# Router logits taken from eight extra columns of the value and output projections, in an attention and mixture-of-experts layer

### Which function is being tuned?

```python
# x: (32, 256, 128) fp32; 16 heads of 8; 8 experts, top 2, inner size 256
def feature(x, R):
    x = x / sqrt(8)
    return exp(x @ R - 0.5 * sum(x * x, -1))          # per head
q, k, v = heads(x @ Wq.T + bq), heads(x @ Wk.T + bk), heads(x @ Wv.T + bv)
qf, kf = feature(q, R), feature(k, R)
kv = einsum('bhnd,bhne->bhde', kf, v)
out = einsum('bhnd,bhde,bhn->bhne', qf, kv, 1 / (sum(qf, -1) + 1e-8))
x = layernorm(x + out @ Wo.T + bo)
weights, idx = top_k(softmax(x @ router_w.T), 2)
weights /= sum(weights) + 1e-6
y = sum over the two of weight * ((silu(x @ gate_e) * (x @ up_e)) @ w2_e)
x = layernorm(x + y)
```

### What was edited?

Since the layer norm subtracts the mean and scales by one factor per token, the logits are the residual times centred router weights, times that factor. The centred router weights become eight more columns of the value weights (for the part of x), and, multiplied by the output weights, eight more columns of the output weights; biases of both are added by bf16 products. The top 2 are ranked on unscaled logits, and their gaps are scaled before the exponential. The output projection moves to the next turn; ranking and places move to turn c, statistics and row writing to turn d. ScalarE, not VectorE, copies the values out, ahead of the queries' exponential. The squares of the queries stay fp32 and go through one fp32 product. The loop of turns is written out, and the rounding of the experts' weights spreads over eight turns.

```diff
-            straight(0, 4)
-            with eng.Fori(4, EARLY_GROUPS + 2, 2) as i:
...
-            straight(EARLY_GROUPS + 2, GROUPS + 3)
+            straight(0, GROUPS + 3)
...
@@ ScalarE, turn
-                if live(a):
-                    act.wait_ge(ac_sq, 2 * a + 1)
-                    nc.scalar.activation(q_sq_hi[:, :], q_sq[:, :], ACT.Copy).then_inc(ac_q2, 1)
...
+                if live(d):
+                    act.wait_ge(dv_norm, d + 1)
+                    nc.scalar.activation(exp8[:, :, :], gap8_norm[:, :, :], ACT.Exp).then_inc(ac_exp8, 1)
...
                 if live(a):
+                    act.wait_ge(pe_v, a + 1)
...
+                    for m, half in enumerate(v_halves):
+                        st = nc.scalar.activation(v_ext[:, par, 2 * m:2 * m + 2, :],
+                                                  half.rearrange("p (t d) -> p t d", t=2), ACT.Copy)
+                    st.then_inc(ac_v, 1)
                     act.wait_ge(pe_fq, a + 1)
...
-                if live(c):
-                    act.wait_ge(pe_x2T, c + 1)
-                    nc.scalar.activation(x2T[:, :, :], B[6][:, :].rearrange("p (t d) -> p t d", t=GT),
-                                         ACT.Copy).then_inc(ac_x2T, 1)
@@ VectorE, turn: statistics of d first, then
+                    for m, part in enumerate(column_halves(0, DIM)):
+                        st = nc.vector.tensor_tensor(resid[:, par, 2 * m:2 * m + 2, :], part,
+                                                     x_all[:, c * GT + 2 * m:c * GT + 2 * m + 2, :], ALU.add)
+                    st.then_inc(dv_res, 1)
+                    for m, part in enumerate(column_halves(DIM, WIDE)):
+                        st = nc.vector.tensor_tensor(logit[:, 2 * m:2 * m + 2, :], part,
+                                                     v_ext[:, par, 2 * m:2 * m + 2, DIM:WIDE], ALU.add)
+                    st.then_inc(dv_logit, 1)
...
+                    nc.vector.tensor_tensor(gap8_norm[:, :, :], gap8[:, :, :], bc(rstd[:, :], 2, [P, GT, 8]),
+                                            ALU.mult).then_inc(dv_norm, 1)
...
-                    nc.vector.tensor_tensor(q_sq_lo[:, :], q_sq[:, :], q_sq_hi[:, :].bitcast(F32),
-                                            ALU.subtract).then_inc(dv_q2, 1)
...
-                    nc.vector.tensor_tensor(v_tok[:, :, :], B[0][:, :].rearrange("p (t d) -> p t d", t=GT),
-                                            bc(bv_s[:, :], 1, [P, GT, DIM]), ALU.add).then_inc(dv_v, 1)
@@ TensorE, turn
+            def add_bias(half, which):
+                nc.tensor.matmul(half, ones_b[:, :], bias_split[:, which, :, :].rearrange("p t d -> p (t d)"),
+                                 start=True, stop=False, skip_group_check=True)
...
+                if live(c):
+                    pe.wait_ge(ac_attT, c + 1)
...
+                    for half in out_halves:
+                        add_bias(half, O_BIAS)
+                    for t in range(GT):
+                        mm = nc.tensor.matmul(out_halves[t // 2][:, (t % 2) * WIDE:(t % 2 + 1) * WIDE], attnT[:, t, :],
+                                              wo_ext[:, :], start=False, stop=(t % 2 == 1), skip_group_check=True)
+                    mm.then_inc(pe_wo, 1)
...
-                    pe.wait_ge(dv_q2, a + 1)
-                    nc.tensor.matmul(B[1][:, :], neg_half_sum[:, :], q_sq_hi[:, :], start=False, stop=False)
-                    nc.tensor.matmul(B[1][:, :], neg_half_sum[:, :], q_sq_lo[:, :],
-                                     start=False, stop=True).then_inc(pe_fq, 1)
+                    nc.tensor.matmul(B[1][:, :], neg_half_full[:, :], q_sq[:, :], start=False, stop=True).then_inc(pe_fq, 1)
...
+                    for half in v_halves:
+                        add_bias(half, V_BIAS)
+                    for t in range(GT):
+                        mm = nc.tensor.matmul(v_halves[t // 2][:, (t % 2) * WIDE:(t % 2 + 1) * WIDE],
+                                              xT[:, par, t * P:(t + 1) * P], wv_ext[:, :],
+                                              start=False, stop=(t % 2 == 1), skip_group_check=True)
...
-                    for t in range(GT):
-                        mm = nc.tensor.transpose(B[6][:, t * P:(t + 1) * P], rows_now[:, par, t, 0:DIM], ident[:, :])
-                    mm.then_inc(pe_x2T, 1)
...
-                    for t in range(GT):
-                        mm = nc.tensor.matmul(B[7][:, t * EXPERTS:(t + 1) * EXPERTS], x2T[:, t, :], router_s[:, :],
-                                              start=True, stop=True)
-                    mm.then_inc(pe_logit, 1)
```

More of the change, by code:

```diff
@@ L58 @@
 ROW2 = ROW + DIM
+WIDE = DIM + EXPERTS
+V_BIAS, O_BIAS = range(2)
 VISITS = 2
@@ L475, in _ @@
             nc.gpsimd.memset(ones8[:, :], 1.0)
[L476 removed]
+            nc.gpsimd.memset(bias_split[:, :, :, :], 0.0)
+            nc.gpsimd.memset(bias_row[:, :, :], 0.0)
             pool.wait_ge(c_pool, 3)
@@ L510, in scatter @@
                         in_offset=None).then_inc(scattered[1 - par], 16)
-                if live(c):
-                    pool.wait_ge(dv_eps, c + 1)
+                if live(d):
+                    pool.wait_ge(dv_eps, d + 1)
+                    if not first(d):
+                        pool.wait_ge(ac_rows, d)
                     nc.gpsimd.tensor_tensor(rstd[:, :], var_eps[:, :], minus_half[:, :], ALU.pow).then_inc(pl_rstd, 1)
[L515 to L519, removed]
+                    pool.wait_ge(dv_slot, d + 1)
+                    pool.wait_ge(dv_pay, d + 1)
+                    pool.wait_ge(ac_rows, d + 1)
                     for t in range(GT):
@@ L610, in turn @@
                                          ACT.Copy).then_inc(ac_attT, 1)
[L611 to L614, removed]
+                if 0 <= i < EXPERTS:
                     act.wait_ge(w13_in, 16)
-                    round_weights(range(i * EXPERTS // 4, (i + 1) * EXPERTS // 4))
+                    round_weights([i])
             turn(-1, 1)
@@ L703, in xT_copy, with column_halves @@
                                         blk_xT_hi[:, u % 2, :].bitcast(F32), ALU.subtract).then_inc(d_xTc, 1)
+            def column_halves(lo, hi):
+                return [half.rearrange("p (t d) -> p t d", t=2)[:, :, lo:hi] for half in out_halves]
             def turn(i, par):
                 n, a, b, c, d = i + 1, i, i - 1, i - 2, i - 3
+                if live(d):
+                    dve.wait_ge(dv_res, d + 1)
+                    for t in range(GT):
+                        st = nc.vector.bn_stats(stats[:, t, :], resid[:, 1 - par, t, :])
+                    st.then_inc(dv_stat, 1)
+                    constants_stand(dve)
+                    dve.wait_ge(dv_stat, d + 1)
+                    for t in range(GT):
+                        st = nc.vector.bn_aggr(meanvar[:, t, :], stats[:, t, :])
+                    st.then_inc(dv_mv, 1)
+                    dve.wait_ge(dv_mv, d + 1)
+                    nc.vector.tensor_scalar(var_eps[:, :], meanvar[:, :, 1], LN_EPS, None,
+                                            ALU.add).then_inc(dv_eps, 1)
                 if live(c):
                     dve.wait_ge(pe_wo, c + 1)
-                    if isinstance(c, int) and c < 3:
+                    if c < 3:
                         dve.wait_ge(x_in_a, 16 * 3)
@@ L731, in turn @@
                     xT_copy(1, 1)
-                if live(a):
-                    dve.wait_ge(ac_q2, a + 1)
-                    nc.vector.tensor_tensor(q_sq_lo[:, :], q_sq[:, :], q_sq_hi[:, :].bitcast(F32),
-                                            ALU.subtract).then_inc(dv_q2, 1)
[L737 to L763, removed]
-                            picked[:, :, :].rearrange("p t (k e) -> p t k e", k=VISITS), AX_X, ALU.add).then_inc(dv_slot, 1)
-                    dve.wait_ge(dv_wd, d + 1)
-                    nc.vector.tensor_tensor(wden2[:, :], wden[:, :], exp8[:, :, 1], ALU.add).then_inc(dv_wd2, 1)
-                    nc.vector.tensor_copy(pay[:, :, TOKEN:TOKEN + 1].bitcast(I32), tok_i[:, bass.ds(d * GT, GT)].unsqueeze(2))
-                    nc.vector.tensor_tensor(share2[:, :], exp8[:, :, 1], share[:, :], ALU.subtract)
-                    dve.wait_ge(dv_wd2, d + 1)
-                    nc.vector.reciprocal(w_first[:, :], wden2[:, :]).then_inc(dv_w1, 1)
@@ L781, in turn @@
                 if live(d):
+                    dve.wait_ge(ac_exp8, d + 1)
+                    nc.vector.tensor_reduce(sum8[:, :], exp8[:, :, :], AX_X, ALU.add).then_inc(dv_sum, 1)
+                    nc.vector.scalar_tensor_tensor(share[:, :], exp8[:, :, 1], -1.0, swapped[:, :],
+                                                   ALU.add, ALU.mult).then_inc(dv_share, 1)
+                    dve.wait_ge(dv_sum, d + 1)
+                    nc.vector.tensor_scalar(wden[:, :], sum8[:, :], 1e-6, 1.0, ALU.mult, ALU.add).then_inc(dv_wd, 1)
+                    dve.wait_ge(dv_share, d + 1)
```

(158 more changed lines are left out.)

191 lines of the change are left out of this document (60 added, 131 removed).

### Where does the old version spend its time?

One profiled execution on the slowest core, in us unless ns is written; L12 is line 12 of the kernel. 1 busy time (PEld: TensorE's weight loads), 2 busy tenths in 40 slices (PEclk: granted clock), 3 DMA queues, 4 the chain that ended last, 5 costly groups with the idle time before them and its releaser, 6 DMA issues.

```text
span 450.4 us, 11058 instructions
## 1 busy us (share of the span) xinstructions
PE 400.6 (89%) x2656; PEld 344.4 (76%) x2656; DVE 331.2 (74%) x1632; ACT 280.8 (62%) x761; POOL 231.2 (51%) x245
## 2 busy tenths in 40 slices
PE   3899989999999998966999999999799999999910
PEld 3677778888888887754788888888588888888800
DVE  4467888888888888954668756656369999999950
ACT  2767667777777776524455555555357787878740
POOL 4010555555555554544666666566403667676772
PEclk9999999999999999965799999999799999999965
DMA  7695111111111110140177555453544444444110
GB/s 277 191 331 132 49 48 49 47 47 47 47 47 47 47 47 26 31 104 25 58 185 207 148 133 146 138 132 111 154 127 111 138 134 135 126 129 126 51 54 7
DMA packets 40796, 47.19 MB, mean 105 GB/s; under 512 B 6499, under 2 KB 36070, under 8 KB 40496
## 3 DMA queue, kind: packets, MB, share of 16 engines
q1 hardware_dynamic: 33104, 28.80, 24.5%
q0 software_dynamic: 7648, 17.85, 11.1%
HBM read 26.18 MB, written 20.84 MB: 104 GB/s over the span
## 4 chain that ended last, share of the span: by engine, by line
PE 70%; DVE 14%; issue 6%; POOL 3%; ACT 3%; DMA 2%; POOLq 0%; DVEq 0%; SPq 0%; ACTq 0%
PE bank L1141 20%; PE bank L1289 12%; PE bank L1115 7%; PE bank L1280 6%; PE bank L1248 3%; PE bank L1132 3%; PE bank L1205 3%; PE bank L1195 3%; PE bank L1184 2%; PE bank L1258 2%; PE bank L1241 2%; POOL upper_rows L532 2%; DVE stats L718 2%; PE bank L1229 1%; PE bank L1213 1%
## 5 line engine op out<-in xcount | busy, mean ns | idle before, releaser
L634 ACT ACTIVATE silu_g<-bank 128x256 f32<-128x256 f32 x140 | 53.8, 384 | 70.6 <-PE bank L1141 70.6
L544 POOL DMA_INDIRECT out<-w_s,to_token x70 | 68.5, 978 | 53.0 <-ACT w_s L647 39.6
L986 DVE TENSOR_TENSOR hidden<-silu_g,bank 128x256 f32<-128x256 f32 x140 | 58.9, 421 | 46.9 <-ACT silu_g L634 43.2
L505 POOL DMA_INDIRECT lower_rows<-rows_now x64 | 68.2, 1065 | 41.1 <-DVE rows_now L785 26.5
L1289 PE MATMUL bank<-w_s,hiddenT 128*128 x560 | 86.1, 277 | 1.2 <-DVE w_s L1001 1.1
L532 POOL DMA_INDIRECT upper_rows<-blk_in x70 | 67.1, 959 | 34.9 <-issue 29.4
L1289 PEld LDWEIGHTS bank<-w_s,hiddenT 128*128 128x128 f32 x560 | 74.0, 193 | 1.6 <-issue 1.6
L1141 PE MATMUL bank<-w_hi,blk_xT_hi 128*128 x140 | 68.6, 490 | 1.4 <-DVE blk_xT_lo L702 1.2
L514 POOL TENSOR_TENSOR rstd<-var_eps,minus_half 128x4 f32<-128x4 f32 x16 | 21.9, 1370 | 82.4 <-DVE var_eps L727 82.4
L1141 PE MATMUL bank<-w_hi,blk_xT_lo 128*128 x140 | 56.8, 406 | 0.0
L638 ACT ACTIVATE hiddenT<-bank 128x256 f32<-128x256 f32 x140 | 55.0, 393 | 2.6 <-PE bank L1280 2.4
(11 more groups left out here) (184 smaller groups left out, 898.0 us busy)
## 6 DMA issues: line engine op xcount, KB each, us to landing
blk_in<-upper_rows SPq DMA_DIRECT2D x70, 130.0 KB, 2.4
blk_in<-lower_rows SPq DMA_DIRECT2D x70, 66.0 KB, 2.7
x_in<-in_x SPq DMA_DIRECT2D x16, 256.0 KB, 2.9
x_all<-in_x SPq DMA_DIRECT2D x16, 256.0 KB, 5.5
w_s<-in_w SPq DMA_DIRECT2D x1, 2048.0 KB, 9.7
upper_rows<-fill_upper SPq DMA_DIRECT2D x13, 130.0 KB, 4.0
upper_rows<-blk_in POOLq DMA_INDIRECT x70, 3.0
out<-w_s,to_token POOLq DMA_INDIRECT x70
```

The costliest lines, as they stand in the source:

```text
L505: pool.indirect_dma_start(out=lower_rows[:, :], out_offset=bass.IndirectOffsetOnAxis(ap=rows_now[:, 1 - par, t, SLOT_NOW:SLOT_NOW + 1].bit ...
L544: pool.indirect_dma_start(out=out_rows_v[:, :], out_offset=bass.IndirectOffsetOnAxis(ap=to_token[:, b:b + 1], axis=0), in_=out_rows[:, b % ...
L634: nc.scalar.activation(silu_g[:, u % 2, :], B[u % 2][:, 0:INNER], ACT.Silu).then_inc(d_silu, 1)
L986: nc.vector.tensor_tensor(hidden[:, u % 2, :], silu_g[:, u % 2, :], B[u % 2][:, INNER:2 * INNER], ALU.mult).then_inc(d_mul, 1)
```

### How long did it take before?

| what | us |
|---|---|
| time, median of 3 runs | 453.49 |
| profiled execution, own time | 452.16 |
| its span in the profile | 450.4 |
| TensorE matmuls busy | 400.6 |
| VectorE busy | 331.2 |
| ScalarE busy | 280.8 |
| GpSimd busy | 231.2 |

### What was predicted before the run?

The prediction took TensorE's list to bound the attention turn until VectorE's ring closes. Its terms, -12 us over the turns, -3 at the stage's end and +1.5 at the head, were given as 440.5 us, range 434 to 447.

### What happened to the run time?

Faster: a run takes 2.5% less time than it did.

The changed kernel took 441.81 us (median of 4 runs, 441.0 to 442.56); beside it the kernel before took 453.23 us (median of 4, 451.6 to 453.87). The ratio is 0.9753, 95% interval 0.972 to 0.9786. The profiled execution took 441.4 us, with a span of 439.7 us where the kernel before had 450.4.

What follows compares the result with a forecast made beforehand.

Steps and rivals of the forecast that it cites:

- TensorE sets the turn: Attention stage: TensorE is nearly the limit, 44.39 of 45 us busy; work taken off its list shortens the turn.
- The net of -0.65 us of TensorE work a turn: Attention stage, each turn: TensorE work dropped less work added, estimated at -0.65 us.
- -0.3 us of waits in every turn: Attention stage: TensorE is no longer held by the transposed output and the squares' remainder, -0.3 us a turn.
- 11.3 us: Attention stage, kernel before: the time taken for one turn, a group of 512 tokens.
- not 12: Attention stage: the gain forecast over some fourteen full turns, -12 us.
- VectorE's ring of 10.2 us: Attention stage: VectorE's loop from transposed input through projections, residual, ranking, remainder and attention, 10.2 us, allowing 10.4 us a turn.
- -3 us at the end of the stage: Attention stage's end: last group's transposes and router passes go, its normalisation and exponential move ahead of first gates; net -3 us.
- +1.5 us at the head: Before the first value projection: a longer chain of constants costs +1.5 us.
- the wait that was named: At the head: the first value projection waiting for the longer chain of constants, the forecast's source of +1.5 us.

### Why was the prediction right, and where it missed?

The forecast was 440.5 us, 434 to 447, faster with 0.93; the kernel took 441.81, ratio 0.9753. The main cause of the gain is the one named: TensorE's list of work sets the length of a turn in the attention stage, and the change makes that list 0.6 us shorter. In plain turns 0.45 us of it arrives, over fifteen turns 6.8 of the 15.2 us that were gained between the openings of turns 1 and 16. The rest came from waits for VectorE and ScalarE that were not forecast as they stood: 4.0 us in two early turns that round weights, 2.6 with the loop, and 1.8 mostly in the first turn and in two single ones.

- **TensorE sets the turn: right.** With only transposes and router passes put back on TensorE, in place of those that the change drops, a turn took 11.60 us where it takes 10.26, and the kernel 456.21 us, 1.0104 times the time before: 1.34 us a turn, for instructions that take 1.25, are worth more than the whole gain.
- **The net of -0.65 us of TensorE work a turn: right.** By starts, the dropped and replaced pieces take 3.78 us in a turn of the kernel before with its loop written out, and what stands for them in the changed kernel 3.18: -0.60.
- **-0.3 us of waits in every turn: wrong for the plain turn.** It was to come from the transposed output and the squares' remainder. A plain turn of the kernel before with its loop written out takes 10.71 us and one of the changed kernel 10.26, -0.45, so waits took some 0.15 us of the shorter list back instead of adding 0.3 to it. The output projection used to cover ScalarE's exponential of the keys; without it an estimated 0.4 us of each turn goes in waiting for that (its weight load stands idle for 0.29 us of it in the trace).
- **The waits that did go: mis-placed.** After each return of the loop VectorE started 0.48 us late and TensorE then waited 0.30 us for the queries' remainder; the loop written out alone gave 2.6 us over the turns. The two turns that open at 40.3 and 53.4 us took 13.1 and 12.4 us, since two experts' rounding stood ahead of the squares on ScalarE and VectorE; TensorE waited up to 1.3 us in each for the remainder. They now take 10.3 us: 4.9 us less in sum, of which 0.9 is the plain 0.45 each. The prediction reckoned with neither and took 11.3 us, the mean over all of these, for the plain turn. So the turns gave 15.2 us and not 12: that they gave enough although the forecast waits did not come is luck.
- **Spreading the rounding is no cause by itself.** In the kernel before with its loop written out, it cost 2.5 us over the turns and took the ratio back to 1.0. The changed kernel takes one rounding a turn without growing, because its ScalarE and VectorE have lost larger passes: with the two passes for the queries' squares put back (0.63 and 0.69 us), the turns that round weights took 10.65 us against 10.35. Whether it would take two roundings in a turn was not tried.
- **VectorE's ring of 10.2 us: wrong, it was drawn too long.** With rounded squares put back, 0.69 us more on VectorE and 0.63 us on ScalarE, a turn took 9.93 us, so even with that pass the ring is no longer than this. That small VectorE instructions start about 0.1 us apart, though each shows some 0.16, is a likely reason, but the ring's sum was not taken apart. In turns that round weights the same kernel took 10.65 us, and TensorE waited in them for VectorE's attention output and ScalarE's copy of the values, so there these engines do hold it.
- **The fp32 product for the squares is neutral.** It costs 0.86 us of TensorE where two rounded products cost 0.47 from start to start, and frees a pass each on VectorE and ScalarE. Without it the kernel took 440.47 us, ratio 0.9776 (0.9733 to 0.982), not told apart from 0.9753.
- **Values copied ahead of the queries' exponential: not counted, and the rest hangs on it.** With that order reversed a turn took 11.89 us and the kernel 462.27 us, ratio 1.022: the next transposes of the input share a bank with the values and wait for their copy.
- **-3 us at the end of the stage: wrong, the sign turned.** From the opening of turn 16 to the experts' first gate (Silu) it takes 26.4 us where it took 25.0. Dropping the router's pieces did give 5.3 us from the last group's inverse root to the first gate (4.5 us, before 9.7). But the statistics of that group moved to the next turn, and its variance stands 19.8 us after the opening of turn 16 where it stood 15.0; and on GpSimd the root queues behind four scatters and starts 2.1 us after the variance, before 0.3. The prediction has neither term. With the root placed after two scatters TensorE's stall fell from 7.73 to 5.85 us and the kernel took 439.23 us, ratio 0.9701. The rows' 1.63 us and the load of Silu's table, 1.28 us, follow the root in line; both stood in line before the first gate in the kernel before too. The Trainium skill, in "ScalarE: Activation LUTs", section "What ACT_TABLE_LOAD costs", gives 1283 ns for the load and about 2.66 us with a drain; in this trace the load takes 1.28 us and Silu begins 1.29 us after the load does, so the shorter figure is the one that counts here.
- **+1.5 us at the head: mis-sized, 2.7 measured, and not by the wait that was named.** The first value projection did not wait for the constants. The first projection starts at 11.76 us instead of 9.87, since the products that fold the router's weights stand ahead of it on TensorE: 1.9 us. The rest is the first turn's fp32 product, 1.22 us where the two rounded ones took 0.71, and the first biases, 0.24 us.

The misses, 3.2 us more from the turns, 4.3 less at the end and 1.2 at the head, cancel in part and leave 2.3 us; so the total is closer than its terms. Two slips in the arithmetic stand beside them: -0.65 and -0.3 over fourteen turns are -13.3 us and not -12, and the terms as given (-12, -3, +1.5) lead from 453.49 to 440.0 and not 440.5.

### What carries over to other kernels?

When one engine is busy for nearly all of a repeated stage, as TensorE was here for 44.39 of 45 us, price a change by that engine's starts, not by busy times. Then ask two things: what the moved work used to cover (here ScalarE's exponential of the keys), and what the turns with extra work wait for (here two turns gave 4 us more than the others). Work taken off the last turns must be followed through every in-order queue, the quiet engine's too: here a one-microsecond root behind four scatters held the kernel. An order that looks free on an engine with slack may not be: copying the values after the queries' exponential cost 1.63 us a turn, as the next transposes wait for the bank.

### What did the runs show of the hardware?

Between the two visits to the experts TensorE waits for the first blocks, and how long the clock then stays low varied with the kernel. In the changed kernel (windows: us; busy PE, PEld, DVE, ACT, POOL; granted clock; DMA share; GB/s):

```profile
308.00:312.00 4.00, 1.28 (x7) 0.71 (x6) 0.64 (x2) 0.28 (x1) 2.52 (x3) 0.75 0.62 157
312.00:316.00 4.00, 3.86 (x12) 2.78 (x12) 1.40 (x5) 1.66 (x6) 0.00 (x0) 0.50 0.57 188
```

With the router's passes put back the same point reads:

```profile
322.00:326.00 4.00, 3.23 (x22) 2.49 (x20) 2.07 (x6) 1.33 (x5) 2.88 (x3) 1.00 0.41 135
326.00:330.00 4.00, 2.92 (x12) 1.72 (x12) 1.40 (x5) 1.65 (x6) 1.93 (x2) 1.00 0.93 287
```

In the first, TensorE stood still for 2.21 us before the first block and the clock fell to its lower level, 1.2 GHz (0.50), over the next stretch; in the second it stood still for 0.77 us and stayed at 2.4 GHz. From the 70th gate to the 100th it took 51.2 us in the first and 47.8 in the second. The profiled run of the kernel with its loop written out and the rounding spread had a mean clock of 0.965, where its other runs had 0.944 to 0.950, and took 447.33 us, 4.4 under its own median; its clock stayed up longer here and at the end of the attention stage. So a difference of 3 to 4 us between kernels of this kind can come from that one point, and turns should be compared by their openings.

At the lower level rounded products of 512 columns start 0.43 us apart (194.08 and 194.51 us in the changed kernel), at the upper one 0.23. The Trainium skill, in "TensorE: Matmul & The Clock Gate", section "Wait — 56ns, not 53.3ns?", gives 426.7 and 215.7 ns from start to start for back-to-back products of 512 columns; the first agrees with the 0.43 us, and the second is a little shorter than the 0.23 us that this trace shows.
